# A vision tower's first layers on one core: the low half of the patches on VectorE in place of POOL

**Profile.** The page is one execution under the profiler, slowest core; times in us unless marked ns, Lnnn a source line. Parts: engine busy times, 40 slices in busy tenths (PEclk is TensorE's granted clock), DMA queues, the critical chain, the costliest instruction groups (busy, mean ns, idle before and its releaser), DMA issues. The chain is left out here.

```text
span 2580.7 us, 54617 instructions
## 1 busy us (share of the span) xinstructions
PE 2147.6 (83%) x20464; PEld 1464.7 (57%) x20464; DVE 1743.8 (68%) x3841; ACT 1386.1 (54%) x2556; POOL 968.0 (38%) x930
## 2 busy tenths in 40 slices
PE   2989797997979989798897989979874199999933
PEld 1656565665656656565565656656543177777722
DVE  3658769587685867858688695876854566666523
ACT  2556555555555555555565555555543266666600
POOL 4133333433334343433433334333233433433444
PEclk9999898998989989899898999989896599999955
DMA  4000101001010010100101010010001444444288
GB/s 154 2 23 23 38 25 39 32 20 38 25 45 26 20 38 25 47 24 20 38 30 46 25 38 32 20 38 7 26 7 37 157 127 132 136 135 129 93 215 230
DMA packets 75014, 152.43 MB, mean 59 GB/s; under 512 B 9292, under 2 KB 50552, under 8 KB 71304
## 3 DMA queue, kind: packets, MB, share of 16 engines
q1 hardware_dynamic: 59720, 107.83, 13.6%
q0 software_dynamic: 15040, 41.11, 4.6%
HBM read 88.39 MB, written 60.51 MB: 58 GB/s over the span
## 5 line engine op out<-in xcount | busy, mean ns | idle before, releaser
L256 PE MATMUL bank<-x_h,wah 128*128 128x384 f16 x1056 | 355.1, 336 | 1.0 <-DVE x_l L860 1.0
L257 PE MATMUL bank<-x_l,wah 128*128 128x384 f16 x1056 | 354.6, 336 | 0.0
L258 PE MATMUL bank<-x_h,wal 128*128 128x384 f16 x1056 | 353.7, 335 | 0.0
L511 POOL TENSOR_TENSOR hid_l<-full,hid_h 128x384 f16<-128x384 f32 x192 | 180.6, 941 | 357.4 <-ACT hid_h L758 357.4
L256 PE MATMUL bank<-hid_h,wah 128*128 128x384 f16 x768 | 258.7, 337 | 19.4 <-issue 18.7
L257 PE MATMUL bank<-hid_l,wah 128*128 128x384 f16 x768 | 259.2, 338 | 0.0
L258 PE MATMUL bank<-hid_h,wal 128*128 128x384 f16 x768 | 258.5, 337 | 0.0
L1198 POOL DMA_INDIRECT chosen_rows<-ey,goes_to x156 | 155.4, 996 | 255.0 <-DVE eshare L1359 193.5
L756 ACT ACTIVATE full<-bank,col 128x384 f32<-128x384 f32 x384 | 218.5, 585 | 54.9 <-PE bank L258 53.1
L858 DVE CAST hid_h<-full 128x384 f16<-128x384 f32 x192 | 123.7, 644 | 168.1 <-ACT full L756 166.2
L502 POOL TENSOR_TENSOR pat_l<-raw,pat_h 128x2304 f16<-128x2304 f32 x24 | 109.2, 4551 | 224.3 <-ACT pat_h L751 223.2
(11 more groups left out here) (281 smaller groups left out, 6576.5 us busy)
## 6 DMA issues: line engine op xcount, KB each, us to landing
raw<-patches SPq DMA_DIRECT2D x24, 1152.0 KB, 5.2
xs<-sorted_rows SPq DMA_DIRECT2D x78, 258.0 KB, 2.8
yt<-chosen_rows SPq DMA_DIRECT2D x32, 576.0 KB, 5.3
residual_dram<-hin SPq DMA_DIRECT2D x24, 384.0 KB, 2.8
eres<-residual_dram SPq DMA_DIRECT2D x24, 384.0 KB
out<-ob SPq DMA_DIRECT2D x16, 289.0 KB, 4.8
staged<-layer_weights SPq DMA_DIRECT2D x6, 768.0 KB, 6.2
out<-ob SPq DMA_DIRECT2D x16, 288.0 KB, 4.9
```

Of the source, the lines that this page charges most:

```text
L256: pe.matmul(o, wh, xh, start=(k == 0), stop=False)
L257: pe.matmul(o, wh, xl, start=False, stop=False)
L258: mm = pe.matmul(o, wl, xh, start=False, stop=(k == len(terms) - 1))
L511: pool.tensor_tensor(hid_l[:, k % CH, m, :], full[:, plan_full[stage, k, m][0], :], hid_h[:, k % CH, m, :], ALU.subtract).then_inc(S[stage ...
```

**Old kernel.**

- time, median of 3 runs: 2584.09 us (2579.69 to 2586.33)
- the profiled execution's time: 2582.43 us
- its span: 2580.7 us
- granted clock of TensorE, mean: 0.912 of full speed
- PE busy: 2147.6 us (83%)
- VectorE (DVE) busy: 1743.8 us (68%)
- ACT busy: 1386.1 us (54%)
- POOL busy: 968.0 us (38%)
- POOL pat_l, line 502: 24 times, 109.2 us, 4551 ns each
- ACT pat_h, line 751: 24 times, 2122 ns each (median)

**Task.**

```python
patches = x.reshape(B, C, nH, P, nW, P).transpose(0, 2, 4, 1, 3, 5).reshape(B, nH * nW, C * P * P)
h = jnp.einsum('bnp,dp->bnd', patches, conv_w.reshape(D, -1)) + conv_b
h = _layer_norm(h, ln_w, ln_b)
h = h + _sinusoidal_pe(h.shape[1], D, h.dtype)
identity = h
h = _ffn(h, ff_w1, ff_b1, ff_w2, ff_b2)
h = _windowed_attention(h, qkv_w, qkv_b, proj_w, proj_b)
h = h + identity
h = h + _ffn(h, ff_w1, ff_b1, ff_w2, ff_b2)
h = jnp.concatenate([cls, h], axis=1)
h = h + mingru(layernorm(h))
h = h + experts(layernorm(h))
```

**Modification.** The subtraction that makes pat_l leaves POOL's program for VectorE's, in the same stage of the list, with the same waits, operands and signal. In VectorE's order it stands, for an even tile, behind the value stage's low halves and ahead of the score stage; for an odd tile, behind the var stage and ahead of the GRU and rstd work.

```diff
                 @block.gpsimd
                 def _(pool):
                     for stage, k, lo, hi in entries():
-                        if stage == "patches":
-                            after(pool, "conv_out", k - 1, M - 1)
-                            pool.wait_ge(S["raw_hi"], at("raw_hi", k))
-                            pool.tensor_tensor(pat_l[:, :], raw[:, :], pat_h[:, :], ALU.subtract).then_inc(S["raw_lo"], 1)
-                        elif stage == "var":
+                        if stage == "var":
...
                 @block.vector
...
-                        if stage == "var":
+                        if stage == "patches":
+                            after(dve, "conv_out", t - 1, M - 1)
+                            dve.wait_ge(S["raw_hi"], at("raw_hi", t))
+                            dve.tensor_tensor(pat_l[:, :], raw[:, :], pat_h[:, :], ALU.subtract).then_inc(S["raw_lo"], 1)
+                        elif stage == "var":
```

**Effect.** Change in run time: +0.73%.

The kernel after took 2602.11 us (median of 4, 2601.6 to 2602.41) against 2583.59 us for the kernel before: +18.5 us, a ratio of 1.0073 with a 95% interval of 1.0055 to 1.009. The profiled execution's span is 2600.4 us, against 2580.7 us.

What follows compares the result with a forecast made beforehand. VectorE, working without a gap from vexp_l to hin, was taken to set the time there; +19 us over 11 loops less 4.6 us ahead of the loop gave about +14 us, so 2598 us, range 2589 to 2612.

Steps and rivals of the forecast that it cites:

- VectorE sets the time there, not PE or POOL: At the second norm's mean, PE's 6.72 us stall was laid to VectorE, working without a gap from vexp_l to hin.
- Its price, 2.56 us: The moved subtraction of 2304 elements on VectorE: about 958 + 4 x 400 ns = 2.56 us.
- What comes back from POOL, 0.85 us a loop: The normalisation between vexp_l and hin no longer contends with POOL's pat_l, which gives back about 0.85 us a loop.
- Odd tiles cost nothing: For odd tiles VectorE is idle from 970.4 to 979.6 us, so the subtraction there was to add no time.
- Ahead of the loop -4.6 us: PE's waits for the first two low halves shrink as 4.54 us on POOL become 2.56 on VectorE: -4 to -5 us.
- VectorE does not wait for pat_h: In even tiles pat_h is ready by 907.3 us and vexp_l ends at 907.8, so no wait was expected.
- 19 us for the 11 stretches: Vexp_l to hin in 11 loops: net 1.7 us each, the subtraction less the contention that goes, +19 us.
- The clock at nothing: PE's clock is already at 1.2 GHz after the stall; any stretching of that by a longer stall was priced at nothing.

**Why the prediction was right, and where it was off.**

The main cause of the loss is the place of the even tiles' subtraction: in each of 11 loops VectorE worked without a gap from vexp_l, the low halves of the attention's values, to hin, the token stream for the minGRU; PE stands still for what follows from hin; and the subtraction lengthens exactly that stretch. The 11 stretches grew by 21.7 us and PE's waits behind them by 21.9 (from 82.6 to 104.5 us). With the subtraction kept on VectorE but moved behind the routing's scatter, off this stretch, the kernel took 2576.1 us in place of 2602.1; with it done twice in its place it took 2630.6 us. The stretch itself is 6.98 us with no work for the patches beside it, 7.58 or 8.08 us with POOL's pat_l beside it, 9.57 us with VectorE's pat_l in it and 12.17 us with two, in the loops where VectorE does not wait for ACT (before the change the first loop alone took longer, 9.42 us).

Step by step:

- **VectorE sets the time there, not PE or POOL: right.** PE's long stall went from 6.72 to 8.68 us in the loop that was read, as much as the stretch from vexp_l to hin (8.08 to 10.04 us).
- **Its price, 2.56 us: right.** Taken from the same kind of subtraction at 384 and 768 elements (558 and 958 ns), it measured 2557 to 2560 ns in 24 executions.
- **What comes back from POOL, 0.85 us a loop: right in ten loops, too small in the first.** The normalisation of the attention's weights took 1.66 us (six loops) or 1.15 us (four, not every other one as forecast) while POOL's pat_l ran, and takes 0.56 us without it. The sum over ten loops is 9.0 us. The first loop, which was not looked at, gave 2.4 us: there it had taken 2.99. So 11.4 us came back in place of 9.4.
- **Odd tiles cost nothing: right.** With only the odd tiles on VectorE the kernel took 2582.0 us, a ratio of 0.9997 to the kernel before.
- **Ahead of the loop -4.6 us: right.** PE's two waits for the low half went from 10.5 to 6.0 us, and the first loop's vexp_l came 4.3 us sooner.
- **VectorE does not wait for pat_h, the high half that ACT makes: wrong in 6 of 11 loops.** The forecast read one loop, with 0.5 us to spare. One of the other loops, in the kernel before and in the kernel after:

```profile
589.54 1.99 ACT L775 ACTIVATE vexp_h<-bank 64x384 f16<-64x384 f32 x4 [0.39 <-PE bank L258]
591.55 2.12 ACT L751 ACTIVATE pat_h<-raw 128x2304 f16<-128x2304 f32 x1
591.90 2.27 DVE L911 TENSOR_TENSOR vexp_l<-bank,vexp_h 64x384 f16<-64x384 f32 x4
```

```profile
591.64 1.99 ACT L771 ACTIVATE vexp_h<-bank 64x384 f16<-64x384 f32 x4 [0.62 <-PE bank L258]
592.65 2.27 DVE L911 TENSOR_TENSOR vexp_l<-bank,vexp_h 64x384 f16<-64x384 f32 x4
593.65 2.12 ACT L747 ACTIVATE pat_h<-raw 128x2304 f16<-128x2304 f32 x1
595.88 2.56 DVE L873 TENSOR_TENSOR pat_l<-raw,pat_h 128x2304 f16<-128x2304 f32 x1 [0.95 <-ACT pat_h L747]
```

  ACT, which waited for PE, came to vexp_h and so to pat_h 2.1 us later, while VectorE was only 0.75 us later at vexp_l. The place of PE's lower clock had moved: the granted clock was 0.67 from 565 to 570 us before, and 0.56 and 0.76 from 570 to 580 us after. That the clock is what delayed ACT is argued from this one loop and not shown. The waits are 0.49 to 0.95 us each and lengthen the stretches by 4.6 us in all. This is the term that was missing: 19 us for the 11 stretches were forecast and 21.7 came, as 2.0 us more than forecast also came back from POOL.
- **The clock at nothing: right here, and not safely so.** Outside the stretch, all loops together changed by +0.9 us. But with the second tile's subtraction alone back on POOL, ahead of the loop, the same loops began 2.5 us later and ended 8.5 us later, with the granted clock at 0.93 and 0.92 where it had been 0.94 in two loops. And with the even tiles' subtraction on VectorE behind the scatter, three of ten loops took 3 us more than the others at a lower granted clock (0.93 against 0.95 in the two that were compared). As an estimate from these two, a forecast by durations alone can be off by 6 to 10 us in this kernel for this reason, a third to a half of the effect.

The sum in the trace is then -4.3 (ahead of the loop), + 11 x 2.59 = 28.5 (the subtraction with its 0.03 us of start), - 11.4 (contention gone), + 4.6 (waits for pat_h), + 0.9 = +18.3 us, against 18.5 us between the medians and +14 in the forecast. The 4.1 us between the trace and the forecast (14.2 before it was rounded) are the waits for pat_h (+4.6), the contention (-2.0), and three small terms (+1.5: the price with its start 0.3, the part ahead of the loop 0.3, the rest of the loops 0.9).

Of the contention, the rows say which of VectorE's operations suffer. While POOL's pat_l ran from 907.45 to 911.99 us, in the kernel before:

```profile
909.48 0.56 DVE L920 TENSOR_TENSOR hid_h<-bank,top 128x384 f32<-128x384 f32 x1
909.95 0.54 DVE L925 TENSOR_REDUCE rec<-hid_h 128x6 f32<-128x384 f32 x1
```

and behind them the normalisation, which reads two tiles in SBUF, took 1.66 us. The reduction with one input in SBUF and the subtraction from a bank of PSUM were not slowed. The Trainium skill, "SBUF — State Buffer", section "Who interferes with whom", has the rule: "A DVE instruction with two SBUF inputs contends with a GpSimd instruction that reads SBUF". The ports that the two share are, by that section, an exclusive lock, and the order of issue decides which of the two is blocked. The rows agree on the two inputs and on the full block: the 0.56 us operation ended 0.42 us after POOL's, and with POOL's pat_l moved behind the scatter a subtraction of two SBUF tiles took 5.54 us and ended 0.43 us after it. Two inputs in SBUF are not the only case in the traces: in one loop of that kernel a cast, which reads one tile in SBUF, took 5.10 us, against 0.42 in the same place of other loops, and ended 0.2 us after POOL's operation. In one point the rows leave a question: the trace has that subtraction start at 630.04 us, 0.56 us ahead of POOL's operation at 630.60, and yet it was the one that waited. What the start in the trace marks was not tested.

**What to carry to other kernels.**

Ask of a moved operation which stall ends last where it lands: here 12 subtractions of 2.56 us were free in the odd tiles, and those of the even tiles cost 28.5 us gross in 11 loops, on an engine that is 68 or 69% busy either way. An operation on POOL that is off the path can still hold up one on VectorE that is on it, until POOL's own is done (5 us more in the worst place here), so a long POOL operation is to be put where VectorE is idle or reads PSUM. One tile in SBUF is no safe case: a reduction of one was not slowed, a cast of one was. And a margin read in one loop (0.5 us here) is no margin: read it in several, since loops of one kernel differ by more than that.

**What the hardware showed that was not expected.**

- The size of one collision: with POOL's subtraction moved behind the routing's scatter, 5.54 us for a VectorE operation of 0.56 us in nine of eleven loops (in the other two a cast of one tile took 5.10 and 2.29 us, mostly 0.42 in the same place of the other loops), and behind it a lower clock, 0.68 in the stretch that was read. That kernel took 2612.8 us although the chain from vexp_l to hin was 0.6 to 1.1 us shorter in each loop (2.4 us in the first).
- A shift of 2.5 us ahead of the loop, with no change in the loops, grew to 3.8 us in the first loop and to 8.4 us in the two behind it, and then stayed: these two took 160.3 and 163.0 us instead of 158.3 and 160.4, with the same 1382 matmuls in each. The mean granted clock was lower (0.93 and 0.92 instead of 0.94), so more of their time was at the lower of TensorE's two levels (1.2 and 2.4 GHz). What would place these stretches better was not tried.
